# Where the layer norms' inverse roots and scalings run: moved from GpSimd to VectorE

## The chip, the core and the metric

One core of a Trainium2 chip runs the whole program. Its engines are TensorE (PE in the profile; its weight loads are PEld), VectorE (DVE), ScalarE (ACT), GpSimd (POOL) and SyncE (SP, which issues most transfers). Each engine works through its own list of instructions strictly in the written order, and waits at an instruction until the semaphores that it names have reached their values. The metric is the device time of one execution in microseconds: median 453.62 of three runs (450.7 to 454.16).

## The reference

A decoder layer on x of shape (4, 256, 128), four batches of 256 tokens:

```python
x = _layernorm(x + _L0_attn_ref(x, ...))              # chunked self-attention, 16 heads of 8
x = _layernorm(x + _L0_xattn_ref(x, ctx, ctx, ...))   # cross-attention on 1601 context rows
x = _layernorm(x + _L0_ffn_ref(x, ...))               # 8 experts, the best 2, and a shared one

def _layernorm(x, axis=-1, eps=1e-05):
    m = jnp.mean(x, axis=axis, keepdims=True)
    v = jnp.var(x, axis=axis, keepdims=True)
    return (x - m) / jnp.sqrt(v + eps)
```

The three norms are called LN1, LN2 and LN3 here.

## The kernel before

Tokens lie on the 128 partitions, so that x is eight tiles of 128 tokens by 128 values (`xs`), two tiles for each batch. The program has three stretches. Self-attention runs in ticks (`SELF_JOBS` says what else is done in each tick). Cross-attention runs over 208 steps, 52 for each batch; in a step TensorE makes the scores of four heads (L656), ScalarE their exponentials (L908) and TensorE the products with the values four steps later (L669). The experts of batch b begin while the cross-attention of batch b+1 is under way; for the last batches they go on after it has ended. `CROSS_JOBS` gives each step the side jobs that every engine does at that place of its list: projections, transposes, norms, and an expert's pieces. Of these, `hidden` is an expert's two matmuls into a hidden layer (L698), ScalarE's tanh (L874) and VectorE's two gating products (L1235, L1241); `expert_out` is the matmul back (L709) and VectorE's weighted addition onto `xs` (L1257). Side jobs take turns in three banks of PSUM (a ring); TensorE may claim a bank again only after the job that had it three places earlier was read out.

A norm is done in two parts by two engines. VectorE takes the statistics (L1097, L1100), adds the epsilon, and makes a first guess of the inverse root with integer operations (L1106, L1108). That guess signals `ln_seeded`. GpSimd waits for it, takes three Newton steps of four instructions each (L301, L303, L307, L309), and then scales `xs` tile by tile (L1340). LN1 is taken over two batches at once (four tiles), LN2 and LN3 over one batch (two tiles), so there are two LN1, four LN2 and four LN3. For the last batch, LN2 and LN3 are done by VectorE from beginning to end (`here=True`): three Newton steps of three instructions (L301, L303, L306) and the scalings on L1117, signalled by `last_normed`.

Who waits for a norm: after LN1, TensorE transposes `xs` for the queries (`turn_x`, L596), and GpSimd then adds a bias row to it (`shift_x`, L1312). After LN2, TensorE transposes `xs` for the experts (`turn_y`, L676), six steps or more after the job that feeds the norm. After LN3 only the store to memory follows. On VectorE's list stands, behind each norm, what the next job or step asks for: behind LN1 of the first pair a copy of the attention output out of PSUM (L1071) that TensorE transposes next (L572); behind LN3 of the second batch the copy of the cross-attention output (L1078), for which TensorE waits before it begins the next group's L669; behind LN3 of the third batch the gating products of the last batch's first experts (L1235, L1241).

Of the kernel before, what the change touches and what calls it, by code (L numbers as in the profile page):

```python
# [7 lines left out]
ALU = mybir.AluOpType  # L8
AX = mybir.AxisListType

B, S, D, H = 4, 256, 128, 16
# [3 lines left out]
CHUNKS = S // 128  # L15
# [11 lines left out]
E, F = 8, 2 * D  # L27
# [110 lines left out]
def build(nc, x, xT, ctxT, w_self, w_cross, b_col, b_row, bv_col, w_moe, gate_w, consts, out):  # L138
    ctx = ExitStack()
    with ctx:  # L140
        def sb(name, shape, dt=F32):
            return ctx.enter_context(nc.sbuf_tensor(name, shape, dt))

        def sem(name):
            return ctx.enter_context(nc.semaphore(name))
# [24 lines left out]
        xs = sb("xs", [128, NT, D])  # L170
# [55 lines left out]
        mv = sb("mv", [128, NT, 2])  # L226
        var = sb("var", [128, NT])
        rstd = sb("rstd", [128, NT])
# [12 lines left out]
        ld = {k: sem("loaded_" + k) for k in ("xT", "wself", "bcol", "brow", "x", "cst", "wcross", "bvc", "gate")}  # L241
        moe_loaded = [sem(f"moe_loaded{i}") for i in range(3)]
        pool_step, q_rest_masked, bound_split, shifts_redone = (sem(n) for n in ("pool_step", "q_rest_masked", "bound_split", "shifts_redone"))
        last_normed = [sem(f"last_ln{i}") for i in (2, 3)]
        ln_seeded = [sem(f"ln{i + 1}_seeded") for i in range(3)]
        ctx_loaded = [sem(f"ctx_loaded{r}") for r in range(2)]
        filled = [sem(f"ring_filled{r}") for r in range(NRING)]
        emptied = [sem(f"ring_emptied{r}") for r in range(NRING)]
        dve, warmed = sem("dve_step"), sem("warmed")
# [4 lines left out]
        inter_max, inter_exp, inter_ready, kmbd_ready = (sem(n) for n in ("inter_max", "inter_exp", "inter_ready", "kmbd_ready"))  # L254
# [4 lines left out]
        ln1_done, ln2_done, ln3_done, x_shifted = (sem(n) for n in ("ln1_done", "ln2_done", "ln3_done", "x_shifted"))  # L259
# [38 lines left out]
        def newton_step(engine, done, counted, w, ts):  # L298
            v, y, t, nh = (a[:, ts] for a in (var, rstd, root, neg_half))
            engine.wait_ge(counted, w)  # L300
            w = done(engine.tensor_tensor(t, y, y, ALU.mult))  # L301
            engine.wait_ge(counted, w)
            w = done(engine.tensor_tensor(t, t, nh, ALU.mult))  # L303
            engine.wait_ge(counted, w)
            if counted is dve:
                return done(engine.scalar_tensor_tensor(y, t, 1.5, y, ALU.add, ALU.mult))  # L306
            w = done(engine.tensor_scalar(t, t, 1.5, None, ALU.add))  # L307
            engine.wait_ge(counted, w)
            return done(engine.tensor_tensor(y, t, y, ALU.mult))  # L309

        def until_normed(engine, x, b):
            if b == B - 1:
                engine.wait_ge(last_normed[x - 2], 1)
            else:
                engine.wait_ge((ln2_done, ln3_done)[x - 2], b + 1)

        def before(kind, x, b):
            s = B * (x - 1) + b - 2
# [602 lines left out]
        def _(ve):  # L921
            steps = [0]

            def done(ins):
                steps[0] += 1
                ins.then_inc(dve, 1)
                return steps[0]
# [15 lines left out]
            for c in range(2):  # L943
                ve.wait_ge(nat_k, c + 1)
                w = done(ve.tensor_reduce(kab1[:, 4 * c:4 * c + 4], kf1[:, half(c)].rearrange("p (t n) -> p t n", t=4), AX.X, ALU.max, apply_absolute_value=True))
# [34 lines left out]
            w = done(add_shifts(slice(0, S)))  # L980
# [23 lines left out]
            w = done(ve.tensor_reduce(ksum[:, :], kf1.rearrange("p (t n) -> p t n", t=NT), AX.X, ALU.add))  # L1004
            ve.wait_ge(dve, w)
            w = done(ve.tensor_scalar(ksum[:, :], ksum[:, :], 1.0 / 128, None, ALU.mult))
# [84 lines left out]
                    until_copied(ve, ("turn_o", 1, b, 0), ("turn_o", 1, b, 1))  # L1091
                    ve.tensor_tensor(on[:, b % 2, :, :], on[:, b % 2, :, :], inter[:, 2 * b:2 * b + 2, :], ALU.add).then_inc(on_ready, 1)

            def norm(first, count, kind, here):
                ts = slice(first, first + count)
                for t in range(first, first + count):
                    w = done(ve.bn_stats(stats[:, t, :], xs[:, t, :]))  # L1097
                ve.wait_ge(dve, w)
                for t in range(first, first + count):
                    w = done(ve.bn_aggr(mv[:, t, :], stats[:, t, :]))  # L1100
                ve.wait_ge(dve, w)
                w = done(ve.tensor_scalar(var[:, ts], mv[:, ts, 1], EPS, None, ALU.add))
                ve.wait_ge(dve, w)
                y = rstd[:, ts].bitcast(I32)
                done(ve.tensor_scalar(neg_half[:, ts], var[:, ts], -0.5, None, ALU.mult))
                w = done(ve.tensor_scalar(y, var[:, ts].bitcast(I32), 1, None, ALU.logical_shift_right))  # L1106
                ve.wait_ge(dve, w)
                seed = ve.tensor_scalar(y, y, -1, 0x5F3759DF, ALU.mult, ALU.add)  # L1108
                if not here:
                    seed.then_inc(ln_seeded[kind], 1)  # L1110
                    return
                w = done(seed)
                for _ in range(3):
                    w = newton_step(ve, done, dve, w, ts)
                ve.wait_ge(dve, w)
                for t in range(first, first + count):
                    last = ve.tensor_scalar(xs[:, t, :], xs[:, t, :], mv[:, t, 0:1], rstd[:, t:t + 1], ALU.subtract, ALU.mult)  # L1117
                last.then_inc(last_normed[kind - 1], 1)

            def residual(x, b):  # L1120
                src, free = out_of(("out", x, b))
                if x == 1:
                    ve.wait_ge(x_biased, 1)
                else:
                    ve.wait_ge(x_shifted, b // 2 + 1)
                ts = slice(CHUNKS * b, CHUNKS * (b + 1))
                ve.tensor_tensor(xs[:, ts, :], ps[:, src, 0:S].rearrange("p (t d) -> p t d", t=CHUNKS), xs[:, ts, :], ALU.add).then_inc(free, 1)  # L1127
                if x == 2:
                    until_copied(ve, ("out", 2, b))
                    norm(CHUNKS * b, CHUNKS, 1, b == B - 1)  # L1130
                elif b % 2:
                    until_copied(ve, ("out", 1, b - 1), ("out", 1, b))
                    norm(2 * (b - 1), 4, 0, False)

            def key_bounds(c):
                ve.wait_ge(k_ranged, 8 * (c + 1))
# [106 lines left out]
            def expert_out(b, i, piece):  # L1243
                if piece == 0:
                    return
                src, free = out_of(("expert_out", b, i))
                ts = slice(CHUNKS * b, CHUNKS * (b + 1))
                if i == 0:
                    until_normed(ve, 2, b)
                    until_filled(ve, ("turn_y", b))  # L1250
                    ve.tensor_tensor(xs[:, ts, :], ps[:, src, 0:S].rearrange("p (t d) -> p t d", t=CHUNKS), xs[:, ts, :], ALU.add).then_inc(free, 1)
                    return
                until_copied(ve, ("expert_out", b, i - 1))
                ve.wait_ge(dve, steps[0])
                for p in range(CHUNKS):
                    t = CHUNKS * b + p
                    last = ve.scalar_tensor_tensor(xs[:, t, :], ps[:, src, p * D:(p + 1) * D], gw[:, t, EXPERTS[i]:EXPERTS[i] + 1], xs[:, t, :], ALU.mult, ALU.add)  # L1257
                last.then_inc(free, 1)
                if i == E:
                    until_copied(ve, ("expert_out", b, E))  # L1260
                    norm(CHUNKS * b, CHUNKS, 2, b == B - 1)

            def nothing(*_):
                pass
# [24 lines left out]
        def _(po):  # L1289
# [24 lines left out]
            steps = [0]  # L1314

            def done(ins):
                steps[0] += 1
                ins.then_inc(pool_step, 1)
                return steps[0]
# [9 lines left out]
                    po.tensor_tensor(m1, m1, mean0[:, :, :], ALU.add).then_inc(inter_ready, 1)  # L1329
                    po.wait_ge(inter_ready, b + 1)  # L1330

            def norm(first, count, kind, n):
                ts = slice(first, first + count)
                po.wait_ge(ln_seeded[kind], n + 1)
                w = steps[0]
                for _ in range(3):
                    w = newton_step(po, done, pool_step, w, ts)
                po.wait_ge(pool_step, w)
                for t in range(first, first + count):
                    last = po.tensor_scalar(xs[:, t, :], xs[:, t, :], mv[:, t, 0:1], rstd[:, t:t + 1], ALU.subtract, ALU.mult)  # L1340
                last.then_inc((ln1_done, ln2_done, ln3_done)[kind], 1)

            def norm12(x, b):
                if x == 2 and b < B - 1:
                    norm(CHUNKS * b, CHUNKS, 1, b)
                elif x == 1 and b % 2:
                    norm(2 * (b - 1), 4, 0, b // 2)

            def norm3(b, i, piece):
                if i == E and piece == 1 and b < B - 1:  # L1350
                    norm(CHUNKS * b, CHUNKS, 2, b)

            def nothing(*_):
                pass

            pieces = {"inter_exp": inter_mix, "keys": key_low, "turn_x": shift_x, "out": norm12, "expert_out": norm3}
            po.wait_ge(nat_k, 1)
            po.wait_ge(ld["cst"], 16)
            mask_keys(0)
# [6 lines left out]
            for w in range(TICKS + 1):  # L1366
                for name, *which in SELF_JOBS[w]:
                    pieces.get(name, nothing)(*which)
                if w == 1:
                    for b in range(1, B):  # L1370
                        last = po.memset(vst[:, b, :, :, DH:VW], 1.0)
# [58 lines left out]
```

## Time and profile before

| what | value |
|---|---|
| median of three runs | 453.62 us (450.7 to 454.16) |
| the profiled execution | 451.39 us, of it a span of 449.5 us from first to last instruction |
| PE, busy share of the span | 88% |
| ACT | 59% |
| DVE | 41%, 517 instructions |
| POOL | 21%, 189 instructions |
| chain that ended last, by engine | PE 64%, DVE 12%, POOL 8%, issue 8%, ACT 6% |
| POOL L1340, the scalings | 16.0 us in 20 instructions |
| POOL waiting for the guess | 273.6 us in 8 waits |

The busy share of an engine is an average over stretches with different limits; the granted TensorE clock is given as a share of 2.4 GHz, 1.00 and 0.50 being its two levels. In a timeline a bracket behind a row says how long the engine stood idle ahead of it and what ended that. Waits of GpSimd on the guess cost nothing in themselves: it has little else to do.

### The profile page before, as it was taken

The numbers are of one execution on the slowest core, as the hardware profiler recorded it, in microseconds if no ns is written. First come the engines' busy times: TensorE is split into PE (matmuls) and PEld (weight loads), VectorE is DVE, ScalarE is ACT, GpSimd is POOL, SyncE is SP. The second block draws the span as 40 slices with busy tenths as digits, with TensorE's granted clock in tenths as the row PEclk, the third lists the DMA queues.
The fourth block names the chain that finished last, engine by engine and source line by source line (L and its number), as shares of the span: only waits on it lengthen the run. The fifth ranks groups of instructions, "written<-read, shape, count | busy, mean of one in ns | idle before, by whom it ended". The sixth has DMA issues, their size and how long they took to land.

```text
span 449.5 us, 9904 instructions
## 1 busy us (share of the span) xinstructions
PE 396.4 (88%) x3946; PEld 271.7 (60%) x3946; DVE 184.9 (41%) x517; ACT 265.8 (59%) x323; POOL 94.9 (21%) x189
## 2 busy tenths in 40 slices
PE   5796959599999788799999999999899999969993
PEld 2685746366564354366666766667666666657792
DVE  2766362637574111032313334222233412375776
ACT  3674444177677478487677767767676686502220
POOL 8839655207120000300000113000020120000300
PEclk9899897789999699899999999999999999988998
DMA  8210483585756895534225542142423000000000
GB/s 238 89 56 30 87 153 76 67 108 111 175 138 92 127 240 132 111 64 59 46 40 80 78 67 49 36 70 38 60 38 60 1 13 1 1 1 1 12 1 12
DMA packets 22639, 32.14 MB, mean 72 GB/s; under 512 B 2688, under 2 KB 15936, under 8 KB 22592
## 3 DMA queue, kind: packets, MB, share of 16 engines
q1 hardware_dynamic: 22184, 31.30, 35.8%
q8 instruction: 32, 0.52, 0.5%
q10 hardware_dynamic: 408, 0.20, 0.4%
q14 instruction: 15, 0.12, 0.1%
HBM read 23.58 MB, written 5.44 MB: 65 GB/s over the span
## 4 chain that ended last, share of the span: by engine, by line
PE 64%; DVE 12%; POOL 8%; issue 8%; ACT 6%; DMA 1%; DVEq 0%; SPq 0%; ACTq 0%; POOLq 0%
PE ps L669 20%; PE ps L656 17%; PE ps L698 11%; PE ps L709 6%; ACT probs L908 4%; POOL xs L1340 2%; PE ps L551 2%; PE ps L499 1%; PE ps L455 1%; DVE stats L1097 1%; POOL kst L1299 1%; PE ps L491 1%; DVE mid L1235 1%; DMA xsT<-in_xT 1%; POOL root L307 1%
## 5 line engine op out<-in xcount | busy, mean ns | idle before, releaser
L908 ACT ACTIVATE probs<-ps 128x1024 f32<-128x1024 f32 (+1 forms) x208 | 200.7, 1024 | 84.3 <-PE ps L656 84.0
L656 PE MATMUL ps<-qst,kst 96*128 96x256 bf16 (+1 forms) x832 | 116.1, 280 | 9.1 <-ACT probs L908 8.3
L656 PEld LDWEIGHTS ps<-qst,kst 96*128 96x128 bf16 (+1 forms) x832 | 75.7, 100 | 52.8 <-ACT probs L908 28.3
L669 PE MATMUL ps<-probs,vst 128*9 128x256 f32 (+1 forms) x1664 | 105.0, 389 | 2.8 <-DVE osb L1078 2.7
L698 PE MATMUL ps<-xsT,late 128*128 128x256 f32 x288 | 74.8, 391 | 6.3 <-DVE mid L1241 3.6
L669 PEld LDWEIGHTS ps<-probs,vst 128*9 128x9 f32 (+1 forms) x1664 | 39.8, 92 | 50.3 <-issue 14.6
L301 POOL TENSOR_TENSOR root<-rstd 128x2 f32<-128x2 f32 (+1 forms) x24 | 4.7, 196 | 274.8 <-DVE rstd L1108 273.6
L698 PEld LDWEIGHTS ps<-xsT,late 128*128 128x128 f32 x288 | 51.2, 194 | 15.0 <-DVE mid L1241 3.8
L1235 DVE SCALAR_TENSOR_TENSOR mid<-mid,ps 128x512 f32<-128x512 f32 x36 | 24.8, 688 | 72.5 <-ACT mid L874 72.5
L874 ACT ACTIVATE mid<-ps 128x512 f32<-128x512 f32 x36 | 21.6, 599 | 38.1 <-PE ps L698 38.1
L709 PE MATMUL ps<-late,mid 128*128 128x128 f32 x288 | 39.9, 281 | 1.4 <-DVE mid L1241 1.0
L709 PEld LDWEIGHTS ps<-late,mid 128*128 128x128 f32 x288 | 37.4, 195 | 5.1 <-DVE mid L1241 1.8
L1241 DVE SCALAR_TENSOR_TENSOR mid<-mid,ps 128x512 f32<-128x512 f32 x36 | 24.8, 688 | 31.6 <-PE ps L698 29.9
L1257 DVE SCALAR_TENSOR_TENSOR xs<-ps,gw,xs 128x128 f32<-128x128 f32 x64 | 19.4, 345 | 23.7 <-PE ps L709 23.2
L551 PE MATMUL ps<-kst 64*128 64x128 f32 x256 | 18.2, 296 | 6.1 <-POOL kst L1299 3.6
L1307 POOL TENSOR_TENSOR late<-late 128x400 bf16<-128x400 f32 (+1 forms) x16 | 14.8, 928 | 38.8 <-DVE late L1035 38.7
L551 PEld LDWEIGHTS ps<-kst 64*128 64x128 f32 x256 | 16.5, 204 | 9.6 <-issue 5.6
L824 ACT ACTIVATE probs<-ps 128x1024 f32<-128x1024 f32 x16 | 15.7, 1022 | 9.5 <-PE ps L551 9.5
L1078 DVE COPY osb<-ps 128x256 f32<-128x256 f32 x16 | 6.8, 422 | 34.3 <-PE ps L669 34.1
L1299 POOL TENSOR_SCALAR kst<-probs,cst 128x256 f32<-128x256 f32 x32 | 19.7, 634 | 1.5 <-ACT probs L773 1.5
L499 PE MATMUL ps<-wcross,late 128*128 128x128 f32 (+1 forms) x104 | 16.4, 302 | 3.5 <-DVE xs L1127 3.5
L499 PEld LDWEIGHTS ps<-wcross,late 128*128 128x128 f32 (+1 forms) x104 | 14.6, 208 | 6.5 <-issue 5.1
(155 smaller groups left out, 317.1 us busy)
## 6 DMA issues: line engine op xcount, KB each, us to landing
kst<-key_parts SPq DMA_DIRECT2D x144, 100.1 KB
key_parts<-late SPq DMA_DIRECT2D x12, 300.0 KB, 5.6
late<-in_w_moe SPq DMA_DIRECT2D x9, 384.0 KB, 16.0
late<-in_ctxT SPq DMA_DIRECT2D x4, 800.5 KB, 11.9
qst<-qparts SPq DMA_DIRECT2D x33, 64.0 KB
key_parts<-late SPq DMA_DIRECT2D x4, 300.8 KB, 3.8
xsT<-in_xT SPq DMA_DIRECT2D x1, 512.0 KB, 4.2
xs<-in_x SPq DMA_DIRECT2D x1, 512.0 KB, 9.6
```

Of the source, the lines that this page charges most:

```text
L499: last = pe.matmul(ps[0:LK[t], into, i * D:(i + 1) * D], ctxs[:, b % 2, 128 * t:128 * t + LK[t]], wcross[:, 2, :], start=True, stop=True)
L551: last = pe.matmul(ps[:, 2 * (u % 2) + t, at:at + 128], km[64 * t:64 * t + 64, b % 2, 2 * g + a, c * 128:(c + 1) * 128], qm[64 * t:64 * t ...
L656: last = pe.matmul(ps[0:LK[k], 2 * (m % 2) + j // 2, (j % 2) * S:(j % 2 + 1) * S], kst[0:ROWS, s, j, 128 * k:128 * k + LK[k]], qst[0:ROWS, ...
L669: last = pe.matmul(ps[32 * j:32 * j + VW, O_BANK, 0:S], vst[0:LK[k], b, k, HG * g + j, :], probs[0:LK[k], m % NP, j * S:(j + 1) * S], star ...
L698: last = pe.matmul(ps[:, bank(name), f * S:(f + 1) * S], moe_w[:, e, a * F + f * 128:a * F + (f + 1) * 128], xsT[:, b * S:(b + 1) * S], st ...
L709: last = pe.matmul(ps[:, bank(name), piece * D:(piece + 1) * D], hidden[:, k % 2, f * S + piece * 128:f * S + (piece + 1) * 128], moe_w[:, ...
L874: sc.activation(gated[:, k % 2, :], ps[:, bank(("hidden", b, i, 0)), :], ACT.Tanh, scale=0.5).then_inc(tanh_done, 1)
L908: sc.activation(probs[0:LK[k], m % NP, :], ps[0:LK[k], 2 * (m % 2):2 * (m % 2) + 2, :].rearrange("p b n -> p (b n)"), ACT.Exp, scale=SCALE ...
L1235: ve.scalar_tensor_tensor(gated[:, k % 2, :], gated[:, k % 2, :], 1.0, ps[:, src, :], ALU.add, ALU.mult).then_inc(free, 1)
L1241: ve.scalar_tensor_tensor(hidden[:, k % 2, :], gated[:, k % 2, :], 0.5, ps[:, src, :], ALU.mult, ALU.mult).then_inc(free, 1)
L1257: last = ve.scalar_tensor_tensor(xs[:, t, :], ps[:, src, p * D:(p + 1) * D], gw[:, t, EXPERTS[i]:EXPERTS[i] + 1], xs[:, t, :], ALU.mult, A ...
L1299: last = po.tensor_scalar(km[:, b % 2, i, :], kf1[:, b * S:(b + 1) * S], blocks[:, i:i + 1], minus[:, i:i + 1], ALU.mult, ALU.add)
```

## The change

The second halves of all norms move to VectorE. `norm` on VectorE has no early return any more: after the guess it always takes the three Newton steps and the scalings itself, and signals `ln1_done`, `ln2_done` or `ln3_done`. GpSimd's `norm`, `norm12` and `norm3` are gone, and so are the semaphores `ln_seeded` and `last_normed`. Statistics, number of Newton steps, arithmetic and the order of all other work are as before.

```diff
         def newton_step(engine, done, counted, w, ts):
...
-            if counted is dve:
-                return done(engine.scalar_tensor_tensor(y, t, 1.5, y, ALU.add, ALU.mult))
-            w = done(engine.tensor_scalar(t, t, 1.5, None, ALU.add))
-            engine.wait_ge(counted, w)
-            return done(engine.tensor_tensor(y, t, y, ALU.mult))
+            return done(engine.scalar_tensor_tensor(y, t, 1.5, y, ALU.add, ALU.mult))
 
         def until_normed(engine, x, b):
-            if b == B - 1:
-                engine.wait_ge(last_normed[x - 2], 1)
-            else:
-                engine.wait_ge((ln2_done, ln3_done)[x - 2], b + 1)
+            engine.wait_ge((ln2_done, ln3_done)[x - 2], b + 1)
...
-            def norm(first, count, kind, here):
+            def norm(first, count, normed):
...
-                seed = ve.tensor_scalar(y, y, -1, 0x5F3759DF, ALU.mult, ALU.add)
-                if not here:
-                    seed.then_inc(ln_seeded[kind], 1)
-                    return
-                w = done(seed)
+                w = done(ve.tensor_scalar(y, y, -1, 0x5F3759DF, ALU.mult, ALU.add))
                 for _ in range(3):
                     w = newton_step(ve, done, dve, w, ts)
...
-                last.then_inc(last_normed[kind - 1], 1)
+                last.then_inc(normed, 1)
...
-            def norm(first, count, kind, n):
-                ts = slice(first, first + count)
-                po.wait_ge(ln_seeded[kind], n + 1)
-                w = steps[0]
-                for _ in range(3):
-                    w = newton_step(po, done, pool_step, w, ts)
-                po.wait_ge(pool_step, w)
-                for t in range(first, first + count):
-                    last = po.tensor_scalar(xs[:, t, :], xs[:, t, :], mv[:, t, 0:1], rstd[:, t:t + 1], ALU.subtract, ALU.mult)
-                last.then_inc((ln1_done, ln2_done, ln3_done)[kind], 1)
...
-            pieces = {"inter_exp": inter_mix, "keys": key_low, "turn_x": shift_x, "out": norm12, "expert_out": norm3}
+            pieces = {"inter_exp": inter_mix, "keys": key_low, "turn_x": shift_x}
```

Two places of VectorE's list, before and after. Line numbers differ by some 13 between the files; a name stands for the tile written, and the tiles read.

The first place is LN3 of the second batch, before the change: statistics, the guess, and at once the copy of the cross-attention output.

```order
L1097 BN_STATS stats<-xs 128x6 x2
L1100 BN_AGGR mv<-stats 128x2 x2
L1102 TENSOR_SCALAR var<-mv 128x2
L1105 TENSOR_SCALAR neg_half<-var 128x2
L1106 TENSOR_SCALAR rstd<-var 128x2
L1108 TENSOR_SCALAR rstd<-rstd 128x2
L1078 COPY osb<-ps 128x256
L1235 SCALAR_TENSOR_TENSOR mid<-mid,ps 128x512
```

The same place after the change, from the guess on:

```order
L1099 TENSOR_SCALAR rstd<-rstd 128x2
L299 TENSOR_TENSOR root<-rstd 128x2
L301 TENSOR_TENSOR root<-root,neg_half 128x2
L303 SCALAR_TENSOR_TENSOR rstd<-root,rstd 128x2
L299 TENSOR_TENSOR root<-rstd 128x2
L301 TENSOR_TENSOR root<-root,neg_half 128x2
L303 SCALAR_TENSOR_TENSOR rstd<-root,rstd 128x2
L299 TENSOR_TENSOR root<-rstd 128x2
L301 TENSOR_TENSOR root<-root,neg_half 128x2
L303 SCALAR_TENSOR_TENSOR rstd<-root,rstd 128x2
L1104 TENSOR_SCALAR xs<-xs,mv,rstd 128x128 x2
L1069 COPY osb<-ps 128x256
```

Nine instructions for the Newton steps and one scaling for each tile now stand ahead of the copy that TensorE's next group needs.

The second place is LN3 of the third batch, before the change. Behind the guess stand the gating products of the last batch's experts:

```order
L1108 TENSOR_SCALAR rstd<-rstd 128x2
L1235 SCALAR_TENSOR_TENSOR mid<-mid,ps 128x512
L1241 SCALAR_TENSOR_TENSOR mid<-mid,ps 128x512
L1235 SCALAR_TENSOR_TENSOR mid<-mid,ps 128x512
L1241 SCALAR_TENSOR_TENSOR mid<-mid,ps 128x512
L1251 TENSOR_TENSOR xs<-ps,xs 128x256
```

And after the change:

```order
L303 SCALAR_TENSOR_TENSOR rstd<-root,rstd 128x2
L1104 TENSOR_SCALAR xs<-xs,mv,rstd 128x128 x2
L1222 SCALAR_TENSOR_TENSOR mid<-mid,ps 128x512
L1228 SCALAR_TENSOR_TENSOR mid<-mid,ps 128x512
L1222 SCALAR_TENSOR_TENSOR mid<-mid,ps 128x512
```

Here the gating products are the ones that moved back, by the same eleven instructions. On GpSimd's list nothing is added, and the last rows before the end of the program are those of the keys:

```order
L1299 TENSOR_TENSOR xs<-xs,brow 128x512
L1294 TENSOR_TENSOR late<-late 128x400 x2
L1294 TENSOR_TENSOR late<-late 128x401
L1294 TENSOR_TENSOR late<-late 128x400 x3
L140 UNCONDITIONAL_BRANCH
```

## Rows read from the trace of the kernel before

**Rows 1.** The page: busy time, share of the span, instructions of each engine.
```profile
PE 396.4 (88%) x3946; PEld 271.7 (60%) x3946; DVE 184.9 (41%) x517; ACT 265.8 (59%) x323; POOL 94.9 (21%) x189
```

**Rows 2.** Timeline, last LN2, on VectorE: start us, us, engine, line, instruction, count.
```profile
400.01 0.16 DVE L301 TENSOR_TENSOR root<-rstd 128x2 f32<-128x2 f32 x1
...
401.77 0.60 DVE L1117 TENSOR_SCALAR xs<-xs,mv,rstd 128x128 f32<-128x128 f32 x2
402.29 0.68 DVE L1241 SCALAR_TENSOR_TENSOR mid<-mid,ps 128x512 f32<-128x512 f32 x1
```

**Rows 3.** Timeline, first LN1 and what TensorE does around it.
```profile
60.84 0.17 DVE L1108 TENSOR_SCALAR rstd<-rstd 128x4 int32<-128x4 int32 x1
60.91 0.69 DVE L1071 COPY osb<-ps 128x512 f32<-128x512 f32 x1
...
61.70 1.06 PE L572 MATMUL ps<-cst,osb 128*128 128x128 f32 x8 [1.21 <-issue]
...
68.23 1.12 PE L596 MATMUL ps<-cst,xs 128*128 128x128 f32 x4 [4.57 <-POOL xs L1340]
```

**Rows 4.** Timeline, second LN1 and VectorE behind it.
```profile
107.74 0.61 PE L596 MATMUL ps<-cst,xs 128*128 128x128 f32 x4
...
109.13 0.64 DVE L1025 TENSOR_SCALAR late<-ps,bcol 128x400 f32<-128x400 f32 x1 [2.58 <-POOL late L1307]
...
113.21 1.48 PE L669 MATMUL ps<-probs,vst 128*9 128x256 f32 x24
```

**Rows 5.** Timeline, LN2 of the first batch.
```profile
179.01 0.17 DVE L1108 TENSOR_SCALAR rstd<-rstd 128x2 int32<-128x2 int32 x1
...
181.49 1.94 ACT L908 ACTIVATE probs<-ps 128x1024 f32<-128x1024 f32 x2 [1.35 <-PE ps L656]
...
182.72 1.58 POOL L1340 TENSOR_SCALAR xs<-xs,mv,rstd 128x128 f32<-128x128 f32 x2
...
184.36 0.44 PE L676 MATMUL ps<-cst,xs 128*128 128x128 f32 x2 [2.46 <-POOL xs L1340]
...
184.63 1.04 PE L656 MATMUL ps<-qst,kst 96*128 96x256 bf16 x8
...
186.77 2.75 PE L669 MATMUL ps<-probs,vst 128*9 128x256 f32 x24 [0.55 <-DVE osb L1078]
```

**Rows 6.** Timeline, LN2 of the second and third batch.
```profile
255.64 0.17 DVE L1108 TENSOR_SCALAR rstd<-rstd 128x2 int32<-128x2 int32 x1
...
258.69 1.06 PE L709 MATMUL ps<-late,mid 128*128 128x128 f32 x8
...
260.96 0.44 PE L676 MATMUL ps<-cst,xs 128*128 128x128 f32 x2 [0.78 <-POOL xs L1340]
...
337.85 0.44 PE L676 MATMUL ps<-cst,xs 128*128 128x128 f32 x2 [0.78 <-POOL xs L1340]
```

**Rows 7.** Timeline, LN3 of the first batch: VectorE's next gating product.
```profile
278.93 0.69 DVE L1235 SCALAR_TENSOR_TENSOR mid<-mid,ps 128x512 f32<-128x512 f32 x1 [2.77 <-ACT mid L874]
```

**Rows 8.** Timeline, LN3 of the second batch.
```profile
356.96 0.17 DVE L1108 TENSOR_SCALAR rstd<-rstd 128x2 int32<-128x2 int32 x1
...
357.85 1.05 PE L669 MATMUL ps<-probs,vst 128*9 128x256 f32 x16 [0.55 <-DVE osb L1078]
```

**Rows 9.** Timeline, LN3 of the third batch.
```profile
419.91 0.69 DVE L1235 SCALAR_TENSOR_TENSOR mid<-mid,ps 128x512 f32<-128x512 f32 x1
...
420.65 1.13 PE L698 MATMUL ps<-xsT,late 128*128 128x256 f32 x4 [0.96 <-DVE mid L1235]
```

**Rows 10.** Timeline, TensorE after its wait for the last LN2.
```profile
403.02 3.78 PE L698 MATMUL ps<-xsT,late 128*128 128x256 f32 x8 [3.59 <-DVE mid L1241]
...
408.31 1.90 PE L698 MATMUL ps<-xsT,late 128*128 128x256 f32 x8
```

**Rows 11.** Stretches: length, PE busy (instructions), granted clock, DMA share, GB/s.
```profile
187.00:188.00 1.00, 1.00 (x12) 0.50 0.52 93
...
404.00:405.00 1.00, 1.00 (x4) 0.50 0.00 0
```

More of the change, by code:

```diff
@@ L243, in build @@
         pool_step, q_rest_masked, bound_split, shifts_redone = (sem(n) for n in ("pool_step", "q_rest_masked", "bound_split", "shifts_redone"))
-        last_normed = [sem(f"last_ln{i}") for i in (2, 3)]
-        ln_seeded = [sem(f"ln{i + 1}_seeded") for i in range(3)]
         ctx_loaded = [sem(f"ctx_loaded{r}") for r in range(2)]
@@ L1129, in residual @@
                     until_copied(ve, ("out", 2, b))
-                    norm(CHUNKS * b, CHUNKS, 1, b == B - 1)
+                    norm(CHUNKS * b, CHUNKS, ln2_done)
                 elif b % 2:
                     until_copied(ve, ("out", 1, b - 1), ("out", 1, b))
-                    norm(2 * (b - 1), 4, 0, False)
+                    norm(2 * (b - 1), 4, ln1_done)
             def key_bounds(c):
@@ L1260, in expert_out @@
                     until_copied(ve, ("expert_out", b, E))
-                    norm(CHUNKS * b, CHUNKS, 2, b == B - 1)
+                    norm(CHUNKS * b, CHUNKS, ln3_done)
             def nothing(*_):
@@ L1330, in inter_mix @@
                     po.wait_ge(inter_ready, b + 1)
-            def norm(first, count, kind, n):
-                ts = slice(first, first + count)
-                po.wait_ge(ln_seeded[kind], n + 1)
-                w = steps[0]
-                for _ in range(3):
-                    w = newton_step(po, done, pool_step, w, ts)
-                po.wait_ge(pool_step, w)
-                for t in range(first, first + count):
-                    last = po.tensor_scalar(xs[:, t, :], xs[:, t, :], mv[:, t, 0:1], rstd[:, t:t + 1], ALU.subtract, ALU.mult)
-                last.then_inc((ln1_done, ln2_done, ln3_done)[kind], 1)
[L1343 to L1351, printed above, removed]
             def nothing(*_):
                 pass
-            pieces = {"inter_exp": inter_mix, "keys": key_low, "turn_x": shift_x, "out": norm12, "expert_out": norm3}
+            pieces = {"inter_exp": inter_mix, "keys": key_low, "turn_x": shift_x}
             po.wait_ge(nat_k, 1)
```

## The prediction

> **What bounds the kernel now.** First the page's busy shares [rows 1]: TensorE is busy for 88% of the span, VectorE for 41%, GpSimd for 21%. So neither the engine that gives the work away nor the one that takes it is the bound on average, and the norms can cost time in two ways only: TensorE waits for a norm, or TensorE waits for something that stands behind a norm on VectorE's list. The second view is therefore what TensorE waited for: it stood idle for a scaled `xs` four times, 4.57 us in LN1 [rows 3] and 2.46, 0.78 and 0.78 us in LN2 [rows 5, 6]. The third is the timeline at each of the eight norms that move (two LN1, three LN2, three LN3): there one reads what VectorE does next and who needs it. The fourth is the granted clock by stretches, since a wait of TensorE can cost more than its own length: after the waits of 2.46 and 3.59 us the clock stood at 0.50 of 2.4 GHz for a while [rows 5, 10, 11].
>
> **What a norm costs on each engine.** The last LN2 already runs on VectorE, so nothing has to be guessed: from the first Newton instruction at 400.01 to the scalings at 401.77 are 1.76 us, the two scalings take 0.52 until the next instruction starts at 402.29, together **2.28 us** [rows 2]. With four tiles (LN1) it is 1.76 + 4 x 0.26 = **2.80 us**. On GpSimd an LN2 takes from the end of the guess at 179.18 to the end of the scalings at 184.30, **5.12 us** [rows 5]; LN1 takes from 61.01 to just before L596 at 68.23, **7.2 us** [rows 3]. So a norm is ready 2.8 us (LN2, LN3) or 4.4 us (LN1) sooner, and everything behind it on VectorE comes 2.28 or 2.80 us later unless VectorE was idle there. On GpSimd nothing is added; on SP only the stores wait for other semaphores, and each store can only start sooner. Now place by place (minus is a gain).
>
> *First LN1: -0.7, between -1.6 and 0.* The 4.57 us wait does not simply go. The norm is ready at 61.04 + 2.80 = 63.84, but the copy L1071 then starts at 63.84 and not at 60.91, and TensorE's transposes L572, which come ahead of the waiting L596, start 2.93 later, at 64.63. Between L572 and the wait lay 63.66 - 61.70 = 1.96 us of work. At full clock L596 then starts at 66.6, a gain of 1.6. But TensorE has now been idle from 61.70 - 1.21 = 60.49 to 64.63, and behind such waits the work ran at half clock; then the 1.96 us take 3.9, L596 starts at 68.5, and what is gained is only that the clock rises sooner. I take -0.7, near the middle.
>
> *Second LN1: 0, between -0.7 and +0.7.* L596 did not wait here [rows 4], so the faster norm gives nothing. VectorE's copies of keys and values slip by 2.80, but VectorE later waited 2.58 us for GpSimd's key piece L1307, which itself stood behind the norm on GpSimd. That wait covers the slip, since GpSimd is now free. If it did not, TensorE's L669 at 113.21 would come up to 0.7 later.
>
> *LN2, first batch: -2.9, between -3.7 and -1.6.* VectorE is idle behind the guess. The norm is ready at 181.5, before TensorE gets there at 181.90, so the wait of 2.46 goes [rows 5]. Not all of it is won: the second half of L656 needs the exponentials that ScalarE ends at 183.43, so that group ends near 184.1 and not at 185.67, a gain of 1.6. The wait also had a tail: L669, 24 of them, took 2.75 at half clock, 1.48 at full clock [rows 4, 5]. Without the wait I expect full clock: another 1.3.
>
> *LN2, second batch: -0.55; third: -0.65.* Each loses its wait of 0.78 [rows 6]. In the second batch the gating product L1235 behind the guess moves to 255.84 + 2.28 = 258.12 and takes 0.69 [rows 9]; L709 needs its bank at 258.69, so 0.2 comes back. In the third, by the same working, 0.1. Bounds for both: -0.8 and 0.
>
> *LN3, first batch: 0.* Behind the guess VectorE has small gate operations and then waited 2.77 us for ScalarE [rows 7]; 2.28 fits into that. Without that wait it would cost 2.3.
>
> *LN3, second batch: +3.4, between +2.1 and +5.0.* The copy L1078 moves from 357.37 to 357.16 + 2.28 = 359.44, and TensorE's L669 from 357.85 to 359.9: +2.1, with nothing to absorb it, since TensorE is the bound there and ScalarE waits for TensorE. Its wait grows from 0.55 to 2.6 [rows 8], as long as the 2.46 of rows 5, after which the clock fell. I add that tail's 1.3; twice its length gives the upper end.
>
> *LN3, third batch: +4.9, between +2.4 and +7.4.* The gating product L1235 moves from 419.91 to 420.02 + 2.28 = 422.30. TensorE waited for it already (0.96), so L698 moves by 2.35 [rows 9], in a stretch where TensorE has no other work, to a wait of 3.3. The nearest row is the same stretch's wait of 3.59: behind it eight L698 took 3.78 where they take 1.90, and TensorE was back at full clock at 408.31 [rows 10, 11]. From 403.02 that is 5.3 us at half speed, 2.6 lost. I take 2.35 + 2.6; a spell of twice that length is the upper end.
>
> **The sum.** -0.7 + 0 - 2.9 - 0.55 - 0.65 + 0 + 3.4 + 4.9 = **+3.5 us**. The profiled execution took 451.39 (its span 449.5 and 1.9 around it), so the sum gives 454.9. That execution lies 2.2 below the median of the three runs, 453.62; they spread over 3.5 us, so I put half of the difference on top and predict **456.0**, 0.5% above the median before. A measurement of this kernel can tell about 1% from no change, here 4.5 us: below 449.1 or above 458.2.
>
> **A rule on the clock.** By rows 10 a TensorE wait of 3.59 us is followed by work at half speed, and the two new waits are costed by that. The Trainium skill, "TensorE: Matmul & The Clock Gate", section "HAM oscillation — how this bites in real kernels", says that waits which stop TensorE long enough throttle its clock again, and that the price is paid at every such wait; the trace agrees (3.78 against 1.90 us for the same eight matmuls).
>
> **The rivals.**
> 1. *The clock holds at both new waits.* For: a wait of 0.96 us left it at full speed, and the next L698 took its usual time [rows 9]. Against: waits of 2.46 and 3.59 did not, and the new ones are 2.6 and 3.3. The sum without the two tails is 3.5 - 1.3 - 2.6 = -0.4: 451.0 by the profiled time, 452.1 with half the difference. If the tail after the first batch's LN2 also stays as it is, 1.3 more. Chance 0.22. The same page, section "What's actually happening", says that the clock's rise comes at a different point from run to run and that for modelling its penalty is under 1% of a typical span and not to be fitted; with all three tails left out of the sum it would be +0.9, 452.3 by the profiled time.
> 2. *Slower by more than 1%: the last batch's experts run at half clock for long.* Place: the third batch's LN3. From 423 on TensorE has the experts' matmuls one behind the other; it decides whether the clock is up again after the 5.3 us seen in rows 10, since each further microsecond at half speed costs half a one. With both later LN3 terms at their upper ends the sum is 3.5 + 1.6 + 2.5 = +7.6: 459.0, or 460.1 with half the difference. For: every norm's wait of more than 2 us had a tail (L596 took 1.12 in rows 3 and 0.61 in rows 4; rows 5; rows 10). Against: in that stretch it was no longer than 5.3. Chance 0.20.
> 3. *The additions on VectorE are free.* VectorE is busy for only 41% [rows 1], and only the gains stay: -4.8, so 446.6, or 447.7 with half the difference. Against it stand rows 8 and 9, where TensorE waits for the very next instruction on VectorE's list. The Trainium skill, "Perfetto Trace Analysis", section "Optimizing Scalar/DVE Operations", says to offload work, even to GpSimd, where VectorE is saturated; it is not, and by that rule nothing speaks for leaving the roots on GpSimd. Chance 0.05.
> 4. *The change does not do what it says.* The order of instructions shows all of them moved; chance 0.01, and then no change.
>
> **Numbers.** The forecast (456.0, its own range 453 to 459) has 0.52. Above 458.2 lie rival 2 and a fifth of the forecast less some of rival 2's lower part: 0.28. Below 449.1 lies rival 3 alone: 0.05. Within 1%: 0.67. The range 450.5 to 460.5 holds the forecast, rival 1 and most of rival 2, and leaves out rival 3 and the ends of the others.
>
> **What would show each step.** In the profile after the change GpSimd has 73 instructions (116 fewer: 8 norms of 12 Newton instructions, and 20 scalings) and VectorE 609 (92 more: 8 times 9, and 20). TensorE's wait ahead of the transposes after LN2 is gone in all three batches; the first LN1's wait moves from L596 to L572 and is about 4 us. TensorE waits some 2.6 us for the copy after the second batch's LN3, and some 3.3 us for the gating product after the third batch's, with the clock at 0.50 behind both. The prediction is wrong if the clock stays at 1.00 there (rival 1), if the clock's spells shift so that a tail that is counted as gone comes back after LN2 of the first batch, or if VectorE's slip after the second LN1 reaches TensorE.

## The result: 0.75% slower, by gains at LN2 and larger losses behind LN3

The changed kernel takes 456.55 us, median of 20 executions (454.56 to 460.07), against 453.76 for the kernel before in the same sessions (450.6 to 458.07). The ratio is **1.0075**, 95% interval 1.0056 to 1.0094: a real but small loss, within the 1% that was called no change. The forecast was 456.0, within 450.5 to 460.5. A ratio leaves out the few executions that lay well above the fastest ones of their kernel; a median takes all.

The page of the changed kernel, to be read against [rows 1]: the span, and busy time, share and instructions of each engine.

```profile
span 453.1 us, 9872 instructions
PE 397.9 (88%) x3946; PEld 273.6 (60%) x3946; DVE 203.0 (45%) x609; ACT 265.3 (59%) x323; POOL 58.2 (13%) x73
```

The move itself is as counted: VectorE has 92 instructions and 18.1 us of busy time more, GpSimd 116 instructions and 36.7 us less. By busy time the two engines together do 18.6 us less work, and the kernel is slower. Averages say nothing here; the places do.

The two profiles can be laid over each other, because every engine runs the same list in both except for the moved instructions. The table gives the start of the same instruction in both; the last column is what the stretch above it won (-) or lost (+).

| instruction (place) | before | after | difference | change since the row above |
|---|---|---|---|---|
| ScalarE, second turned output (start-up and self-attention) | 55.50 | 54.60 | -0.90 | -0.90 |
| ScalarE, queries (behind first LN1) | 72.80 | 70.40 | -2.40 | -1.50 |
| ScalarE, third turned output | 76.72 | 73.80 | -2.92 | -0.52 |
| TensorE, first scores of the cross-attention | 87.69 | 88.61 | +0.92 | **+3.84** |
| ScalarE, `turn_x` out (behind second LN1) | 109.33 | 111.18 | +1.85 | +0.93 |
| ScalarE, `turn_n` out (ahead of LN2, first batch) | 173.19 | 174.95 | +1.76 | -0.09 |
| VectorE, gate logits (behind LN2, first batch) | 191.06 | 189.80 | -1.26 | **-3.02** |
| ScalarE, `turn_y` out (behind LN2, second batch) | 261.44 | 259.51 | -1.93 | -0.67 |
| VectorE, gate logits (behind LN2, third batch) | 344.44 | 341.75 | -2.69 | -0.76 |
| TensorE, values behind the copy (LN3, second batch) | 357.85 | 357.23 | -0.62 | **+2.07** |
| VectorE, gate logits of the last batch | 414.10 | 412.58 | -1.52 | -0.90 |
| TensorE, hidden layer (LN3, third batch) | 420.65 | 421.52 | +0.87 | **+2.39** |
| the end of the span | 449.5 | 453.1 | +3.6 | **+2.73** |

**LN2.** Timeline of TensorE in the changed kernel, the transposes after LN2 in the three batches. They answer to [rows 5] and [rows 6], and no bracket stands behind them any more. The row between the first two is the L669 of [rows 5], which took 2.75 there and takes 1.48 now:

```profile
183.49 0.38 PE L667 MATMUL ps<-cst,xs 128*128 128x128 f32 x2
...
186.96 1.48 PE L660 MATMUL ps<-probs,vst 128*9 128x256 f32 x24 [0.55 <-DVE osb L1069]
...
259.09 0.38 PE L667 MATMUL ps<-cst,xs 128*128 128x128 f32 x2
...
335.21 0.38 PE L667 MATMUL ps<-cst,xs 128*128 128x128 f32 x2
```

Stretch behind the first of them, with its length, TensorE's busy time (and instructions), granted clock, DMA share and GB/s. The clock stood at 0.50 in [rows 11]:

```profile
187.00:188.00 1.00, 1.00 (x20) 1.00 0.45 113
```

**LN3.** Timeline around LN3 of the second batch (VectorE's copy, then TensorE) and of the third (VectorE's gating product, then TensorE):

```profile
356.76 0.42 DVE L1069 COPY osb<-ps 128x256 f32<-128x256 f32 x1
...
357.23 1.05 PE L660 MATMUL ps<-probs,vst 128*9 128x256 f32 x16 [2.63 <-DVE osb L1069]
...
420.79 0.68 DVE L1222 SCALAR_TENSOR_TENSOR mid<-mid,ps 128x512 f32<-128x512 f32 x1
...
421.52 2.07 PE L689 MATMUL ps<-xsT,late 128*128 128x256 f32 x4 [3.35 <-DVE mid L1222]
```

Stretches behind the two waits, same columns:

```profile
358.00:359.00 1.00, 1.00 (x16) 1.00 0.27 77
424.00:425.00 1.00, 1.00 (x7) 0.50 0.00 0
428.00:429.00 1.00, 1.00 (x10) 1.00 0.00 0
```

TensorE's wait grew from 0.55 to 2.63 and from 0.96 to 3.35, against [rows 8] and [rows 9]. After the first the clock stayed at 1.00; after the second it was at 0.50 for some 7 us, and four L689 took 2.07 that had taken 1.13.

**The beginning of the cross-attention** is the surprise of the table: 3.84 us lost between 74 and 89 us, where nothing was moved. First the kernel before: VectorE's second cast of the queries, GpSimd's fill of the key rows, and a later cast of the bounds.

```profile
75.28 0.43 DVE L1146 CAST qparts<-probs 128x512 bf16<-128x512 f32 x1
75.40 5.69 POOL L1379 MEMSET kst<- 24x6408 f32 x1 [4.69 <-PE ps L551]
...
78.85 2.52 DVE L1142 CAST shp<-probs 16x512 bf16<-16x512 f32 x1
```

The same in the changed kernel, with TensorE's next wait and its first scores:

```profile
72.48 5.43 POOL L1345 MEMSET kst<- 24x6408 f32 x1 [2.89 <-PE ps L542]
72.88 5.30 DVE L1133 CAST qparts<-probs 128x512 bf16<-128x512 f32 x1
...
80.15 0.18 PE L606 MATMUL ps<-cst,gap 16*1 16x16 f32 x1 [3.94 <-DVE gap L1147]
...
88.61 1.87 PE L647 MATMUL ps<-qst,kst 96*128 96x256 bf16 x8 [2.39 <-issue]
```

Before, the cast began 0.12 us ahead of the fill and took 0.43; now the fill began 0.40 ahead of the cast, and the cast ended at 78.18, just after the fill at 77.91. The cast ends 4.9 us late. TensorE waits 3.94 us for what stands behind it on VectorE's list, and then, until just before the first scores, at the semaphore of the transfers that bring the late query rows. The kernel before pays for the same fill too, but less: its cast of the bounds takes 2.52 and ends 0.28 us behind the fill; in the changed kernel it takes 0.40.

### The profile page after: what moved, and what is told of

Read it like the earlier page. It is cut to its first block and busy times, and to the rows that moved or that the text cites. A ratio compares the mean times of both kernels' runs of the same rounds, so it can differ in the third digit from the quotient of the medians.

```text
span 453.1 us, 9872 instructions
## 1 busy us (share of the span) xinstructions
PE 397.9 (88%) x3946; PEld 273.6 (60%) x3946; DVE 203.0 (45%) x609; ACT 265.3 (59%) x323; POOL 58.2 (13%) x73
## 5 line engine op out<-in xcount | busy, mean ns | idle before, releaser
L689 PE MATMUL ps<-xsT,late 128*128 128x256 f32 x288 | 76.1, 396 | 8.7 <-DVE mid L1222 5.1
L689 PEld LDWEIGHTS ps<-xsT,late 128*128 128x128 f32 x288 | 51.9, 197 | 17.8 <-DVE mid L1222 6.0
L700 PEld LDWEIGHTS ps<-late,mid 128*128 128x128 f32 x288 | 38.4, 199 | 5.6 <-DVE mid L1228 1.8
L1114 DVE TENSOR_TENSOR xs<-ps,xs 128x256 f32<-128x256 f32 x8 | 3.3, 419 | 27.5 <-PE ps L580 27.5
```

What stands on the lines that cost most here:

```text
L689: last = pe.matmul(ps[:, bank(name), f * S:(f + 1) * S], moe_w[:, e, a * F + f * 128:a * F + (f + 1) * 128], xsT[:, b * S:(b + 1) * S], st ...
L700: last = pe.matmul(ps[:, bank(name), piece * D:(piece + 1) * D], hidden[:, k % 2, f * S + piece * 128:f * S + (piece + 1) * 128], moe_w[:, ...
```

## The experiments

The first theory, A: the cost of the change is the place at which 2.28 us of norm now stand on VectorE's list; behind LN3 of the second batch 2.1 us, of the third 5.1 with the clock's tail; the gains are those of LN2. Its rivals: the work itself costs on VectorE, wherever it stands, or the difference comes from the clock and the beginning of the cross-attention. Theory E came with the table: the 3.84 us are VectorE's cast held up by GpSimd's fill.

All kernels of the experiments are one program with a table of the norms that VectorE finishes (for LN1 of two pairs, for LN2 and LN3 of four batches); the other norms are finished by GpSimd as before. ln3_spread and the kernels with the late fill have one edit more, shown at their place. A norm's end is signalled by `ln_here` where VectorE ends it. The core of it, against the kernel before:

```diff
+ON_VECTOR = ((), (3,), (3,))          # the kernel before; the change is ((0, 1), (0, 1, 2, 3), (0, 1, 2, 3))
...
+        def until_norm(engine, kind, n):
+            here, count = norm_signal(kind, n)
+            engine.wait_ge((ln_here if here else (ln1_done, ln2_done, ln3_done))[kind], count)
...
-                    norm(CHUNKS * b, CHUNKS, 2, b == B - 1)
+                    norm(CHUNKS * b, CHUNKS, 2, b in ON_VECTOR[2])
...
-                if i == E and piece == 1 and b < B - 1:
+                if i == E and piece == 1 and b not in ON_VECTOR[2]:
```

Results, with the ratio to the kernel before on the same chip. The last column is the ratio times 453.6 us, so that kernels of different sessions can be subtracted; such a difference is uncertain by some 1.5 to 2.5 us.

| kernel | on VectorE | median us | ratio, 95% interval | against before, us |
|---|---|---|---|---|
| the change | LN1, LN2, LN3 | 456.55 | 1.0075 [1.0056, 1.0094] | +3.4 |
| ln3_pool | LN1, LN2 | 449.37 | 0.9916 [0.9883, 0.9949] | -3.8 |
| ln3_third_pool | all but the third LN3 | 450.55 | 0.9956 [0.9921, 0.9992] | -2.0 |
| ln3_spread | all, LN3 put off | 449.91 | 0.9907 [0.9884, 0.9930] | -4.2 |
| ln3_only | LN3 | 460.34 | 1.0142 [1.0111, 1.0172] | +6.4 |
| ln2_only | LN2 | 447.46 | 0.9866 [0.9817, 0.9914] | -6.1 |
| ln1_only | LN1 | 453.09 | 0.9994 [0.9973, 1.0015] | -0.3 |
| memset_late | all; fill late | 454.42 | 1.0029 [1.0004, 1.0054] | +1.3 |
| before_memset_late | as before; fill late | 450.54 | 0.9915 [0.9885, 0.9945] | -3.9 |
| ln2_memset_late | LN2; fill late | 445.62 | 0.9820 [0.9793, 0.9847] | -8.2 |
| ln1_ln2_memset_late | LN1, LN2; fill late | 445.13 | 0.9813 [0.9792, 0.9833] | -8.5 |

### LN3 back on GpSimd

```diff
-ON_VECTOR = ((0, 1), (0, 1, 2, 3), (0, 1, 2, 3))
+ON_VECTOR = ((0, 1), (0, 1, 2, 3), (3,))
```

> All four norms LN1 and LN2 on VectorE as in the changed kernel, the three LN3 of the first batches back on GpSimd. Theory A (the loss lies behind LN3 on VectorE's list: 2.1 us at the second batch's LN3, 5.1 at the third's): the kernel is about 7.2 us faster than the changed one (456.55), 449.4, so about 1% faster than before (ratio 0.990), and TensorE's waits at the second and third LN3 are back at 0.5 and 1.0 us. Rival B (the moved work as such costs nothing and the difference is the clock and the beginning of the cross-attention): within 2 us of the changed kernel, 455 to 457, since the stretch from 70 to 97 us is untouched.

Measured: 449.37, 7.2 us below the change, by the medians and by the ratios. Timeline of TensorE at the two places:

```profile
355.03 1.05 PE L676 MATMUL ps<-probs,vst 128*9 128x256 f32 x16 [0.55 <-DVE osb L1085]
...
418.22 1.13 PE L705 MATMUL ps<-xsT,late 128*128 128x256 f32 x4 [0.96 <-DVE mid L1242]
```

Both waits are those of [rows 8] and [rows 9] again, to the hundredth. Rival B falls: the stretch from 70 to 97 us is as in the changed kernel (the cast took 5.30 here too), and yet the time is not.

### Only the third batch's LN3 back on GpSimd

```diff
-ON_VECTOR = ((0, 1), (0, 1, 2, 3), (0, 1, 2, 3))
+ON_VECTOR = ((0, 1), (0, 1, 2, 3), (0, 1, 3))
```

> As the changed kernel, with only the third batch's LN3 back on GpSimd. Theory A: 5.1 us faster than the changed kernel, 451.5, and the wait of 2.6 us behind the second batch's LN3 stays, with the clock at 1.00 or 0.50 behind it. Rival C (the two LN3 cost the same, 2.3 us each, and the rest of the last stretch's loss is the phase of the clock in that one profile): 2.3 us faster, 454.2.

Measured: 450.55, that is 5.4 us below the change by the ratios, and 1.8 above the kernel with all three LN3 on GpSimd. So the third LN3 costs 5.4 (3.5 to 7.3); C, with 2.3 for it, falls. The first two together cost 1.8, which by the two intervals is between -0.4 and 4.0 and so not told apart from nothing. Of the twelve executions seven lie between 448.4 and 450.9, four between 452.3 and 454.6 and one at 455.4. The kernel's timeline shows the longer wait at the second LN3 and the old one at the third:

```profile
357.23 1.05 PE L676 MATMUL ps<-probs,vst 128*9 128x256 f32 x16 [2.62 <-DVE osb L1085]
...
419.12 1.13 PE L705 MATMUL ps<-xsT,late 128*128 128x256 f32 x4 [0.96 <-DVE mid L1242]
```

### Every norm on VectorE, LN3 put off in pieces

This is the run that parts the engine from the place. Against the changed kernel, the Newton steps and scalings of the first three LN3 go into a list, and one piece of it is done behind each of the next routed experts' additions:

```diff
-                for _ in range(3):
-                    w = newton_step(ve, done, dve, w, ts)
...
+                later = [step, step, step, scale]
+                if kind == 2 and first < CHUNKS * (B - 1):
+                    put_off.extend(later)
+                    return
...
                 last.then_inc(free, 1)
+                if put_off and i < E:
+                    put_off.pop(0)()
```

> The changed kernel with every instruction still on VectorE, but the Newton steps and scalings of the first three LN3 put off: one Newton step (0.59 us), or the scalings (0.52), behind each of the next batch's first routed experts' additions, where VectorE idles 0.63 us per expert. Theory A (what costs is where the 2.28 us stand on VectorE's list, not which engine does them): level with the kernel that has LN3 back on GpSimd (449.4), 449 to 451, and no wait of 2.6 or 3.3 us at the second and third LN3. Rival G (92 more instructions on VectorE cost by themselves, wherever they stand): level with the changed kernel, 455 to 457.

Measured: 449.91, ratio 0.9907, level with LN3 on GpSimd (0.9916), with all of the work on VectorE. Rival G falls. TensorE's two waits:

```profile
355.87 1.05 PE L676 MATMUL ps<-probs,vst 128*9 128x256 f32 x16 [0.55 <-DVE osb L1085]
...
419.47 1.13 PE L705 MATMUL ps<-xsT,late 128*128 128x256 f32 x4 [0.96 <-DVE mid L1254]
```

So some 7 us hang on where three times 2.28 us stand on VectorE's list; between the two engines, with the work out of the way, no difference was measured.

### One layer norm at a time

```diff
-ON_VECTOR = ((), (3,), (3,))
+ON_VECTOR = ((), (0, 1, 2, 3), (3,))      # ln2_only
+ON_VECTOR = ((), (3,), (0, 1, 2, 3))      # ln3_only
+ON_VECTOR = ((0, 1), (3,), (3,))          # ln1_only
```

> As before, with only the LN2 of the first three batches moved to VectorE; LN1 and LN3 stay split between the engines. Theory A (LN2 gains 3.0 + 0.7 + 0.7): 4.4 us faster than before, 449.4, ratio 0.990. Rival D (the clock's tail behind the first LN2 is chance and comes back elsewhere): only 2.9 us faster, 450.9. Beside the kernel with LN1 and LN2 moved it also gives the worth of LN1: by theory A's alignment of the two profiles LN1 is worth -1.5 in itself and +3.8 through the fill of GpSimd that then meets VectorE's casts, so this kernel is level with that one or up to 2.5 us faster.

> The kernel before, with only the LN3 of the first three batches moved to VectorE. Theory A: the whole loss without any of the gains, 2.1 us at the second batch and about 5 at the third, 7 us slower than before, 460 to 461, ratio 1.013 to 1.016. Rival L (part of the changed kernel's loss came from the moved LN1 and LN2, and LN3 alone costs only its 2.3 us twice): 458, ratio 1.010 or less.

> The kernel before, with only LN1 moved to VectorE. Theory J (LN1's gain up to the first scores is lost again to the fill, which then holds the cast for 5.3 us, and nothing is left): within 1 us of before, ratio 0.998 to 1.002. Rival M (LN1 gains its 1.5 us): 452, ratio 0.997 or less. Rival K (it costs about 2 us, as the two kernels with the early fill suggest, 449.4 against 447.5): 455.5, ratio 1.004.

Measured: LN2 alone -6.1 us (interval -3.9 to -8.3), LN3 alone +6.4 (+5.0 to +7.8), LN1 alone -0.3 (-1.2 to +0.7). LN3 alone is slower by nearly all that was worked out for it, so L falls. LN2's interval holds theory A's 4.4 and the prediction's 4.1, and more; D's 2.9 falls. Its six executions lie in two groups, 444.6 to 445.7 and 449.2 to 450.7. LN1 is worth nothing, as theory J says: K falls, and M's 1.5 us of gain lies just outside the interval. The three add up to 0.0, and the whole change measured +3.4. The intervals of the three allow about 3 us, so most of the gap can be their width, but it is not settled whether the parts simply add.

For LN1, the timeline of the kernel with LN1 alone shows where its gain can go. With the norm ready sooner TensorE ends its self-attention scores (L558) sooner, and the fill, which waits for them, then begins ahead of the cast:

```profile
72.81 5.43 POOL L1386 MEMSET kst<- 24x6408 f32 x1 [2.89 <-PE ps L558]
73.22 5.31 DVE L1153 CAST qparts<-probs 128x512 bf16<-128x512 f32 x1
```

The kernel with LN2 alone has LN1 as before, and its profile, an execution of the upper group, has a cast of 5.30 too, at 74.18. The kernel with LN3 alone has LN1 as before as well, and there the cast was held although it began 0.06 us ahead of the fill:

```profile
74.81 5.77 DVE L1153 CAST qparts<-probs 128x512 bf16<-128x512 f32 x1
...
74.87 5.43 POOL L1386 MEMSET kst<- 24x6408 f32 x1 [4.64 <-PE ps L558]
```

So the meeting is not the change's alone: the two other kernels with LN1 as before and the early fill both have it. In the one profile of the kernel before the cast began 0.12 us ahead and escaped. Whether other executions of it pay for the fill in full is not shown by a profile; the late fill on it, below, speaks for it.

### The fill put behind the split

Slots 1 and 2 of the keys are needed at the second group, 13 steps after the first. The fill can wait until VectorE has split the queries and the bounds:

```diff
             po.wait_ge(s1_scored, U)
+            po.wait_ge(shift_split, 1)
             po.memset(kst_w[0:EXTRA, SLOT_W:3 * SLOT_W], MINUS_ONES).then_inc(k_rows, 1)
...
-                if m == 0:
-                    pe.wait_ge(k_rows, 2)
+                if m in (0, KT):
+                    pe.wait_ge(k_rows, 1 + m // KT)
```

> The changed kernel, with one more edit: GpSimd's fill of the key rows of slots 1 and 2 (5.4 us) waits until VectorE has split the queries and the bounds, and TensorE waits for it only at the second group. Theory E (VectorE's cast of the queries took 5.30 us and not 0.43 because that fill ran beside it, and the late queries then held the first scores): the cast takes 0.43 again, the first scores come 3 to 4 us sooner, 453 in all. Rival F (the cast is slow for another reason, or the first scores wait for transfers that come no sooner): no change, 456.5, or under 1 us.

> The kernel before, with GpSimd's fill of the key rows put behind VectorE's split of queries and bounds. Theory E (the fill holds up VectorE's casts in the kernel before too, by 2.1 us in its profile and by up to 4.9 in executions where it starts a tenth of a microsecond earlier): 2 to 5 us faster than before, 449 to 451.5. Rival H (only the changed kernel is held up, since its norm is ready sooner): within 1 us of before, 453 to 454.

> LN1 and LN2 on VectorE, the first three LN3 on GpSimd, and the fill put behind the split. Theory A and E together: 3 to 5 us below the kernel without the late fill (449.4), 444.5 to 446.5, ratio to before 0.980 to 0.985. Rival I (as in the changed kernel with the late fill, where the median moved by only 2.1): 447 to 448.

> LN2 alone on VectorE, LN1 and LN3 as before, and the fill put behind the split. Beside the kernel with LN1 moved too it gives LN1's worth without the fill in the way. Theory J (LN1 on VectorE gains 1.5 us in itself, as in the two profiles up to 73 us, and what made it look worse was the fill): 1 to 1.5 us slower than that kernel. Rival K (LN1 on VectorE costs: its second norm holds up the keys and values, 0.7 us or more): level with it or up to 2 us faster.

Timelines of the cast and the first scores: the changed kernel with the late fill, then the kernel before with it, then LN1 and LN2 with it.

```profile
72.37 0.43 DVE L1153 CAST qparts<-probs 128x512 bf16<-128x512 f32 x1
...
84.04 1.87 PE L663 MATMUL ps<-qst,kst 96*128 96x256 bf16 x8 [3.34 <-issue]
```

```profile
74.51 0.43 DVE L1153 CAST qparts<-probs 128x512 bf16<-128x512 f32 x1
...
86.24 1.86 PE L663 MATMUL ps<-qst,kst 96*128 96x256 bf16 x8 [2.82 <-issue]
```

```profile
70.62 0.43 DVE L1153 CAST qparts<-probs 128x512 bf16<-128x512 f32 x1
...
82.37 1.87 PE L663 MATMUL ps<-qst,kst 96*128 96x256 bf16 x8 [3.43 <-issue]
```

The cast takes 0.43 in all of them, and in the changed kernel the first scores come 4.6 us sooner (88.61 to 84.04): theory E holds, and F's other reason for the slow cast falls. In time the late fill is worth 2.1 us on the changed kernel (less than the 3 to 4 expected), 3.9 on the kernel before (H falls), 4.7 on LN1 and LN2 together (I falls) and 2.1 on LN2 alone. The intervals of all four hold 3 us, so it is not shown that it is worth more in one than in another. On the kernel before it is worth no less than on the changed one, though in the two profiles without it only the changed kernel had the long cast: the 3.84 us of the table are a difference of those two executions, and not shown to be a cost of the change.

The Trainium skill, "SBUF — State Buffer", section "Who interferes with whom", says that VectorE in a mode that uses both of its ports and GpSimd contend for one pair of ports, and that whichever issues first holds it for its whole instruction while the other is blocked. The traces of the changed kernel and the kernel before agree: the cast that began after the fill ended 0.27 us behind it, and the one that began 0.12 us ahead took its usual 0.43, with a fill of 5.69 instead of 5.43. The order of the starts in a profile does not settle it at less than that: the cast that began 0.06 us ahead was held to 0.28 us behind the fill's end.

With the fill out of the way, LN1's worth can be read: 0.9813 with it on VectorE against 0.9820 without, intervals overlapping, so LN1's 0.3 us (-1.2 to 1.8) decides neither for J's 1 to 1.5 us nor for K's none or less.

**Best version.** LN1 and LN2 on VectorE, the first three LN3 on GpSimd, and the late fill: 445.13 us, ratio 0.9813 [0.9792, 0.9833], 8.5 us below the kernel before and 11.9 below the change by the ratios. LN2 alone with the late fill is level with it.

## Why the prediction held, and which of its steps missed

- **The price of a norm on VectorE, 2.28 us**, was right: from 418.50 to 420.79 in the third LN3 are 2.29.
- **LN2, first batch, -2.9**: -3.02, made as forecast: 1.58 up to the second half of L656's group (1.6 forecast), the rest with L669 at full clock behind it. The second and third batch, -0.55 and -0.65: -0.67 and -0.76.
- **LN3, first batch, 0**: the difference stays at -1.93 from 259.5 on to the next LN2; VectorE's wait of 2.77 shrank to 0.35.
- **LN3, third batch, +4.9**: 2.39 in the wait and 2.73 behind it, 5.1 in the profile; 5.4 by undoing it. The wait was forecast as 3.3 and is 3.35, and the clock fell.
- **LN3, second batch, +3.4: missed by its tail.** The wait came as forecast (2.63, +2.07), but the clock stayed at 1.00 in this profile, so the term was +2.1, its lower end. The profile of the changed kernel with the late fill has the same wait of 2.62 us with the clock at 0.50 behind it (its timeline, then the stretch):

```profile
352.20 1.05 PE L676 MATMUL ps<-probs,vst 128*9 128x256 f32 x16 [2.62 <-DVE osb L1085]
```

```profile
355.00:356.00 1.00, 1.00 (x4) 0.50 0.00 0
```

  So a wait of this length was followed by either level. Undoing the second and first LN3 together gave 1.8 us, with an interval that does not decide between +2.1 and +3.4.
- **First LN1, -0.7: right in its mechanism, missed in what follows.** The wait moved ahead of the transposes of the copy, as forecast:

```profile
62.94 0.69 DVE L1062 COPY osb<-ps 128x512 f32<-128x512 f32 x1
...
63.73 1.94 PE L563 MATMUL ps<-cst,osb 128*128 128x128 f32 x8 [4.14 <-issue]
...
67.17 1.06 PE L587 MATMUL ps<-cst,xs 128*128 128x128 f32 x4
```

  TensorE ran at half speed from there, the clock rose sooner than before, and 1.5 us were won up to the queries, near the -1.6 end. What followed had no term in the sum. It went by "On GpSimd nothing is added", as if GpSimd then did not matter; but GpSimd's fill came 2.9 us sooner and VectorE's cast only 2.4, so that the fill began first, and in this profile 3.84 us were lost. By time the forecast is not refuted: LN1 alone gave -0.3 us (-1.2 to +0.7).
- **Second LN1, 0: missed by a little.** The wait of VectorE for GpSimd's key piece shrank from 2.58 to 0.90 and took up most of the slip, as forecast. But ahead of that, on the keys that VectorE now takes 2.80 us later, TensorE had to wait, as the prediction named among its signs of being wrong. The row of the kernel before, then of the changed kernel:

```profile
103.16 1.05 PE L499 MATMUL ps<-wcross,late 128*128 128x128 f32 x8
```

```profile
104.92 1.13 PE L490 MATMUL ps<-wcross,late 128*128 128x128 f32 x8 [0.20 <-DVE late L1016]
```

  That is 0.44 of the 0.93 us of the table there; the other 0.49 came before, from the clock, which rose at about 96 and not 94 us.
- **The sum, +3.5** of the profile, against +3.6 measured in the spans: the misses cancelled. The tail that did not come (-1.3), the better first LN1 and what follows it (-0.8 and -0.5), the start-up, where no norm is moved (-0.9), and the stretch up to the last gate logits (-0.9, where the clock stood at 0.50 for 3.4 us behind the last LN2 and not for 6.8) stand against 3.84 lost to the fill and 0.93 behind the second LN1. The total was right partly by luck; the two terms on which its sign rested, LN2 and the third LN3, were right by their working.
- **Rivals.** Rival 3, additions that are free by VectorE's 41%, is refuted by LN3's cost; the spread run shows what is right in it: they are free where VectorE idles. In the profile rival 1 came true at one of the two waits; rival 2 did not come.

## What to carry to other kernels

Price a move between engines at the place in the receiving engine's list, by naming the next instruction there and who waits for it; a share of busy time of 41% did not help against 2.28 us ahead of an instruction that TensorE was already waiting for. If the work has no consumer that is near, it can stay on the receiving engine if it is cut into pieces that stand where that engine idles: that gave back 7 us here. When a move makes something ready sooner, look at what else then starts sooner, on the giving engine too, and beside which instruction it then runs.

## What the runs showed of the hardware

- A GpSimd fill of 24 partitions by 6408 values held a VectorE cast of 0.43 us to 5.30 us in the changed kernel. A cast that began 0.12 us ahead of the fill escaped (the kernel before); one that began 0.06 us ahead took 5.77 (LN3 alone). VectorE's subtraction of two operands (75.75 to 76.44 in the kernel before) ran beside the same fill in its usual 0.69.
- A TensorE wait of 2.6 us was followed by full clock in one profile and by 0.50 in another of nearly the same program; a wait of 3.35 brought 0.50 for 6.8 us in one and for 3.4 in the other. The wide spread of the changed kernel (454.6 to 460.1) is not shown to come from such waits: the kernel before, without the two, spreads as far (450.6 to 458.1).
